# Attention products of two heads side by side on TensorE, in a fused cross-attention and expert kernel

**Trace summary.** How to read it: one execution, slowest core, us unless ns; L and a number is a source line. 1 busy time by engine, 2 the same in 40 slices (tenths; PEclk the granted TensorE clock), 3 DMA queues, 4 the chain that set the end, 5 groups by cost and what they waited for, 6 DMA issues and landing times. The chain is left out here.

```text
span 332.1 us, 6219 instructions
## 1 busy us (share of the span) xinstructions
PE 280.5 (84%) x1914; PEld 196.5 (59%) x1914; DVE 210.5 (63%) x547; ACT 122.2 (37%) x290; POOL 164.8 (50%) x341
## 2 busy tenths in 40 slices
PE   1668966977999999999989979989999974899893
PEld 1423463722766766766656757757676842499892
DVE  3878634465374884975884875795875665266551
ACT  1022104125245447437336317335335411244330
POOL 8589514122425426427626615616427374157675
PEclk9999965585699999999999979999999996999999
DMA  8910040111001011012011011101000024233320
GB/s 267 383 46 1 2 112 0 44 51 33 2 25 40 2 34 33 2 32 64 4 33 56 10 34 28 38 24 51 25 2 32 3 107 178 64 106 93 89 70 18
DMA packets 19167, 18.59 MB, mean 56 GB/s; under 512 B 2736, under 2 KB 16560, under 8 KB 19008
## 3 DMA queue, kind: packets, MB, share of 16 engines
q1 hardware_dynamic: 15744, 10.22, 11.0%
q10 hardware_dynamic: 2016, 4.83, 4.1%
q0 software_dynamic: 1376, 3.16, 2.8%
HBM read 8.77 MB, written 5.34 MB: 42 GB/s over the span
## 5 line engine op out<-in xcount | busy, mean ns | idle before, releaser
L632 POOL TENSOR_SCALAR_AFFINE_SELECT arena<-arena 128x256 f32<-128x256 f32 x128 | 51.5, 429 | 96.1 <-ACT arena L514 96.0
L794 PE MATMUL PS<-arena,vst 128*128 128x256 f32 x256 | 82.1, 403 | 1.6 <-POOL arena L632 1.6
L514 ACT ACTIVATE arena<-PS 128x768 f32<-128x768 f32 x64 | 51.8, 810 | 63.2 <-PE PS L780 62.9
L1174 DVE TENSOR_REDUCE mx<-PS 128x4 f32<-128x1024 f32 (+1 forms) x48 | 58.7, 1222 | 23.7 <-PE PS L815 22.6
L796 PEld LDWEIGHTS PS<-arena,vst 128*128 128x128 f32 x256 | 49.8, 195 | 7.1
L796 PE MATMUL PS<-arena,vst 128*128 128x128 f32 x256 | 50.2, 278 | 0.0
L794 PEld LDWEIGHTS PS<-arena,vst 128*128 128x128 f32 x256 | 39.8, 194 | 9.1 <-issue 5.2
L1160 DVE RECIPROCAL iv<-avs 64x128 f32<-64x128 f32 x32 | 30.1, 944 | 23.1 <-ACT avs L532 21.5
L1087 PE MATMUL PS<-second,vst 128*128 x152 | 31.8, 297 | 0.0
L812 PE MATMUL PS<-ks,qs 32*128 32x256 f16 (+1 forms) x256 | 19.7, 254 | 8.8 <-DVE mx L1174 7.0
L750 POOL DMA_INDIRECT out<-vst,where x19 | 18.8, 992 | 14.5 <-DVE vst L1440 10.0
(11 more groups left out here) (195 smaller groups left out, 480.9 us busy)
## 6 DMA issues: line engine op xcount, KB each, us to landing
vst<-sorted_rows SPq DMA_DIRECT2D x19, 128.5 KB
qs<-parts SPq DMA_DIRECT2D x64, 32.0 KB
ks<-parts SPq DMA_DIRECT2D x60, 32.0 KB
sorted_rows<-blank SPq DMA_DIRECT2D x4, 385.5 KB, 3.7
w<-pack ACTq DMA_DIRECT2D x1, 1040.5 KB, 9.6
X<-x SPq DMA_DIRECT2D x4, 256.0 KB, 8.6
second<-pack ACTq DMA_DIRECT2D x4, 256.0 KB, 10.4
w<-pack ACTq DMA_DIRECT2D x1, 674.0 KB, 7.4
```

Of the source, the lines that this page charges most:

```text
L514: act.activation(probs[:, u % RING, :].rearrange("p (j c) -> p j c", j=2), EX[u % 2], ACT.Exp, scale=SCALE).then_inc(exp_ok, 1)
L632: pool.affine_select(out=blocks, in_=blocks, compare_op=ALU.is_ge, fill=0.0, base=0, pattern=[[0, 2], [1, P]], channel_multiplier=-1).then ...
L794: pe.matmul(out, vst[:, par, 0, h, :], probs[:, u % RING, (T + P) * j:(T + P) * j + T], start=(h % 8 == 0), stop=False, skip_group_check=True)
L1174: dve.tensor_reduce(mx[:, par, of_tile, 2 * slot:2 * slot + 2 * heads].rearrange("p (m j) -> p m j", j=2), max_banks(b, v).rearrange("p j ...
```

**Timings so far.**

| what | value |
|---|---|
| median of 3 runs | 335.28 us |
| the profiled execution | 334.21 us |
| its span in the profile | 332.1 us |
| busy TensorE / VectorE / ScalarE / GpSimd | 280.5 / 210.5 / 122.2 / 164.8 us |
| `weigh`, 256-column products (L794) | 82.1 us busy |
| `weigh`, 128-column products (L796) | 50.2 us busy |
| row maxima (L1174, VectorE) | 58.7 us busy |
| reciprocals of the sums (L1160, VectorE) | 30.1 us busy |

**Task.**

```python
# x: (8, 256, 128), ctx: (8, 64, 128), float32
x = x + xattn(layernorm(x), ctx)      # rfft of queries and keys, product summed over heads, irfft,
                                      # top 11 delays, softmax, values gathered by delay, @ Wo
y = layernorm(x)
y = y + mla_attention(rmsnorm(y))     # 16 heads of 8, latent of 64, rope, causal softmax over 256 tokens
y = y + moe(rmsnorm(y))               # the best of 4 experts, 128 -> 512 -> 128
x = x + y

# inside mla_attention
scores = einsum('bhqd,bhkd->bhqk', q, k) / sqrt(8)
attn = softmax(where(causal, scores, -inf))
out = einsum('bhqk,bhkd->bhqd', attn, v)
```

**Modification.** In `weigh` a head's stationary operand has 64 columns in place of 128, and its output covers 64 partitions: the first head of a unit writes partitions 0 to 63, the second 64 to 127. For each block of keys the two heads' products stand one behind the other. Numerators and sums now lie in blocks of 32 partitions; after the copy of the bank to SBUF, ScalarE copies them with eight 32x256 copies into `denom` and `numer`, and VectorE makes two 128x128 reciprocals and two products per batch in place of four of 64x128 each. The output projection of a batch (`finish`) stands a unit later. The columns of the query and key weights are put in another order once.

In the first stage the transform of the tokens goes by halves of the batches, in banks of 256 columns (L951 and L1255 before). The keys of batches 0 and 1 stand ahead of the first maxima, and two fewer warming products stand there.

```diff
-        vst = sb("vst", [P, 2, TT, H, P])
+        vst = sb("vst", [P, 2, TT, H, SIDE])          # SIDE = 64
 def weigh(pe, b, par, u):
-            for j in range(2):
-                h = 2 * u + j
-                out = weighted(b)[:, h // 8]
-                pe.matmul(out, vst[:, par, 0, h, :], probs[:, u % RING, (T + P) * j:(T + P) * j + T], start=(h % 8 == 0),
-                          stop=False, skip_group_check=True)
-                ins = pe.matmul(out[:, P:T], vst[:, par, 1, h, :], probs[:, u % RING, (T + P) * j + T:(T + P) * (j + 1)],
-                                start=False, stop=(h % 8 == 7), skip_group_check=True)
+            for key, (at, first, last) in enumerate(((0, 0, T), (P, T, T + P))):
+                for j in range(2):
+                    h = 8 * (u // 4) + 4 * j + u % 4
+                    ins = pe.matmul(weighted(b)[SIDE * j:SIDE * j + SIDE, u // 4, at:T], vst[:, par, key, h, :],
+                                    probs[:, u % RING, (T + P) * j + first:(T + P) * j + last],
+                                    start=(u % 4 == 0 and key == 0), stop=(u % 4 == 3 and key == 1),
+                                    skip_group_check=True)
 # ScalarE
+        def side_copies(act, a, row, of_rows):
+            for n, columns in of_rows:
+                for j in range(2):
+                    at = 64 * n + 32 * j
+                    act.activation(a[at:at + 32, :], columns[SIDE * j + row:SIDE * j + row + 32, :], ACT.Copy).then_inc(
+                        parts_in, 1)
+                    if u in (2, 3) and has(i - 1) and has(i):
+                        if u == 2:
+                            act.wait_ge(av_sb, i)
+                            wait(act, attn_ok, 2 * (i - 1))
+                        side_copies(act, (denom, numer)[u - 2], (32, 0)[u - 2], ((0, avs[:, 0:T]), (1, avs[:, T:2 * T])))
 # VectorE
-            dve.reciprocal(rec[:, P * c:P * c + P], avs[P // 2:P, P * c:P * c + P]).then_inc(rec_ok, 1)
+            dve.wait_ge(parts_in, 8 * b + 4)
+            dve.reciprocal(denom[:, P * c:P * c + P], denom[:, P * c:P * c + P]).then_inc(rec_ok, 1)
-            dve.tensor_tensor(attnT[64 * n:64 * n + 64, at:at + P], avs[0:P // 2, P * c:P * c + P],
-                              rec[:, P * c:P * c + P], ALU.mult).then_inc(attn_ok, 1)
+            dve.tensor_tensor(attnT[:, of], numer[:, of], denom[:, of], ALU.mult).then_inc(attn_ok, 1)
 # TensorE, first stage
-            for par in range(2):
-                for f in range(2):
+            for half in range(2):
+                pe.wait_ge(xn_ok, NT // 2 * (half + 1))
+                for n in range(4):
+                    par, f = n // 2, n % 2
+                    if half == 1:
+                        pe.wait_ge(kdft_sb, n + 1)
                     for h in range(TT):
-                        pe.wait_ge(xn_ok, NT)
-                        ins = pe.matmul(PS[:, 2 * par + f, :].rearrange("p (a b) -> p a b", b=P),
+                        ins = pe.matmul(PS[:, 4 * half + n, 0:2 * P].rearrange("p (a b) -> p a b", b=P),
                                         fx[:, h, P * f:P * f + P],
...
-WARM_MAXIMA = 3
+WARM_MAXIMA = 1
             keep_warm(WARM_MAXIMA, 3)
+            pe.wait_ge(latT_sb, 2)
+            keys(pe, 1)
```

More of the change, by code:

```diff
@@ L55 @@
 CHOICES = 7
+SIDE = P // 2
 RING3 = 4
@@ L130, in build @@
         latT = sb("latT", [L, T])
-        vst = sb("vst", [P, 2, TT, H, P])
+        vst = sb("vst", [P, 2, TT, H, SIDE])
+        wq = sb("wq", [P, 2 * P])
+        wk = sb("wk", [P, 2 * P])
         qs = sb("qs", [ODD + SROWS, STACKS, H // 2, T], F16)
@@ L140, in build @@
         avs = sb("avs", [P, 2 * T])
-        rec = iv[0:P // 2].rearrange("p a t -> p (a t)")
+        numer = sb("numer", [P, T])
+        denom = sb("denom", [P, T])
         attnT = sb("attnT", [P, T])
@@ L146, in blocks @@
         def blocks(a, first):
-            return bass.AP(a.tensor, a.offset + first, [list(a.ap[0]), [P * H // 2, 2 * TT], [P + DH, H // 2], [1, DH]])
+            return bass.AP(a.tensor, a.offset + first, [list(a.ap[0]), [4 * SIDE, 4 * TT], [SIDE + DH, H // 4], [1, DH]])
         MISC = PS[:, 7, :]
@@ L257, in build @@
             "rec_ok", "attn_ok", "fin_pe", "x2_ok", "vst_ok"))
-        av_sb, nbias_ok = sem("av_sb"), sem("nbias_ok")
+        av_sb, parts_in, nbias_ok = sem("av_sb"), sem("parts_in"), sem("nbias_ok")
         gate_pe, gate_sb, ratio_ok, early_ok = sem("gate_pe"), sem("gate_sb"), sem("ratio_ok"), sem("early_ok")
@@ L459, in values_back @@
             wait(act, av_pe, UNITS * (b - 1))
-            act.activation(blocks(vst[:, par], 0), MISC[:, 0:T].rearrange("p (n h d) -> p n h d", n=2 * TT, h=H // 2),
+            act.activation(blocks(vst[:, par], 0), MISC[:, 0:T].rearrange("p (n h d) -> p n h d", n=4 * TT, h=H // 4),
                            ACT.Copy).then_inc(v_sb, 1)
@@ L503, in _ @@
             stack(act, 0, 1, 2, 4)
+            latent_turned(act, 1)
+            high_half(act, 1, 0, q_sum, q_hi)
             values_back(act, 0, 0)
-            high_half(act, 1, 0, q_sum, q_hi)
-            latent_turned(act, 1)
+            high_half(act, 1, 1, k_sum, k_hi)
             normed(act, 1)
@@ L530, in _ @@
                         act.wait_ge(av_pe, UNITS * (b + 1))
-                        wait(act, attn_ok, 4 * b)
+                        wait(act, parts_in, 8 * b)
                         act.activation(avs[:], AV, ACT.Copy).then_inc(av_sb, 1)
@@ L535, in _ @@
                         act.wait_ge(av_pe, UNITS * B)
-                        act.activation(avs[:, T:2 * T], weighted(B - 1)[:, 1], ACT.Copy).then_inc(av_sb, 1)
+                        side_copies(act, denom, 32, ((1, weighted(B - 1)[:, 1]),))
+                        side_copies(act, numer, 0, ((1, weighted(B - 1)[:, 1]),))
                         act.wait_ge(sums_pe, 1)
@@ L545, in _ @@
                         high_half(act, i + 2, 0, q_sum, q_hi)
-                    if falls(i, u, -1, 3):
-                        high_half(act, 1, 1, k_sum, k_hi)
                     if u == 4 and has(i) and has(i + 2):
@@ L569, in _ @@
                         act.wait_ge(av_pe, UNITS * (B - 1) + UNITS // 2)
-                        act.wait_ge(attn_ok, 4 * (B - 1))
-                        act.activation(avs[:, 0:T], weighted(B - 1)[:, 0], ACT.Copy).then_inc(av_sb, 1)
+                        act.wait_ge(attn_ok, 2 * (B - 1))
+                        side_copies(act, denom, 32, ((0, weighted(B - 1)[:, 0]),))
+                        side_copies(act, numer, 0, ((0, weighted(B - 1)[:, 0]),))
             def high_features(s, par):
@@ L651, in _ @@
             for n in range(2):
-                pool.memset(blocks(vst[:, n], P // 2), 1.0).then_inc(vst_ok, 1)
+                pool.memset(blocks(vst[:, n], SIDE // 2), 1.0).then_inc(vst_ok, 1)
             for c in range(4):
@@ L828, in finish @@
         def finish(pe, b):
-            pe.wait_ge(attn_ok, 4 * b + 4)
+            pe.wait_ge(attn_ok, 2 * b + 2 if has(b + 1) else 2 * b + 4)
             bank_free(pe)
@@ L888, in queries @@
                 bank_free(pe)
-            pe.matmul(q_bank(b)[:, 0:T], w2[:, WQ:WQ + P], hT[:], start=True, stop=True)
-            pe.matmul(q_bank(b)[:, T:2 * T], w2[:, WQR:WQR + P], hT[:], start=True, stop=True).then_inc(q_pe, 1)
+            pe.matmul(q_bank(b)[:, 0:T], wq[:, 0:P], hT[:], start=True, stop=True)
+            pe.matmul(q_bank(b)[:, T:2 * T], wq[:, P:2 * P], hT[:], start=True, stop=True).then_inc(q_pe, 1)
             if b > 1:
@@ L909, in keys @@
                 bank_free(pe)
-            pe.matmul(k_bank(b)[:, 0:T], w2[0:L, WUK:WUK + P], latT[:], start=True, stop=True)
-            pe.matmul(k_bank(b)[:, T:2 * T], w2[0:L, WUKR:WUKR + P], latT[:], start=True,
+            pe.matmul(k_bank(b)[:, 0:T], wk[0:L, 0:P], latT[:], start=True, stop=True)
+            pe.matmul(k_bank(b)[:, T:2 * T], wk[0:L, P:2 * P], latT[:], start=True,
                       stop=True).then_inc(k_pe, 1)
@@ L946, in _ @@
             pe.wait_ge(fx_in, 16)
-            for par in range(2):
-                for f in range(2):
+            for half in range(2):
[4 more added lines that the diff above has]
+                        pe.wait_ge(kdft_sb, n + 1)
                     for h in range(TT):
-                        pe.wait_ge(xn_ok, NT)
-                        ins = pe.matmul(PS[:, 2 * par + f, :].rearrange("p (a b) -> p a b", b=P),
+                        ins = pe.matmul(PS[:, 4 * half + n, 0:2 * P].rearrange("p (a b) -> p a b", b=P),
                                         fx[:, h, P * f:P * f + P],
-                                        XN[:].rearrange("p (a c h) d -> p c h a d", c=2, h=2)[:, par, h],
+                                        XN[:].rearrange("p (a c h) d -> p c h a d", c=2, h=2)[
+                                            :, par, h, 2 * half:2 * half + 2],
                                         start=(h == 0), stop=(h == TT - 1))
```

(84 more changed lines are left out.)

**Forecast.** The prediction took TensorE to bound the attention, busy 22.46 us in a batch of about 24. From 335.3 us it took 26 us over eight batches and 2 us at the start, giving 307 us, range 294 to 324.

**Effect.** The changed kernel took 342.52 us (median of 4 runs, 337.98 to 348.33), the kernel before 333.81 us beside it (4 runs, 332.32 to 335.38). The prediction was 307 us. The runs of the changed kernel differ from each other by up to 3%, and the mean granted clock goes with them, from 0.804 in the shortest to 0.769 in the longest. The profile is of a run of 340.98 us.

What follows compares the result with a forecast made beforehand.

Steps and rivals of the forecast that it cites:

- the two heads' products overlap: Attention products with the values: column halves overlap partially, saving 0.42 to 0.65 us a unit, 3.4 to 5.2 us a batch.
- the work per batch: Attention, batches of about 24 us: after the change TensorE has 17 to 19 us a batch and VectorE 16.
- the gain per batch: Attention: nearly equal engines wait for each other, so only 3 to 3.5 us a batch count, 26 us over eight.
- the first of these waits: Attention: TensorE waits above all for row maxima on VectorE, 1.22 us each, six to a batch.
- the sum: Whole kernel: 335.3 us less 26 in the attention and 2 at the start gives 307 us.
- the gain at the start: First stage: the 7.10 us token transform starts half earlier and two warming products go, 2 us saved.
- The way to the other side that was named: Attention: column halves don't overlap and ScalarE copies delay exponentials 0.2 us a unit, giving 340 us; slower by over 1%: 0.05.

**Why the prediction was wrong.**

**Failed, and the main cause of the slowdown: the output projection was moved to just ahead of the turned row maxima, which share its PSUM bank.** The prediction had no term for this part of the change; it took the move for neutral. TensorE works in order, and there it waits 0.7 to 1.8 us in each of six batches until VectorE, busy with a row maximum and a low half, has emptied the bank. Put alone into the kernel before, this move made it 15.5 us slower (351.1 against 335.6 us). With the projection alone put back into its old place, the changed kernel went from 342.5 down to 333.5 us, level with the kernel before (333.4). In two further kernels a product of zeros with 256 columns, work without use, stood behind the products of each unit and held the clock up (0.90 and 0.91); there the move cost the same 9 us (341.7 us with it, 332.7 without, the kernel before at 333.4 and 335.6 beside them).

**Right in size, wrong in its reason: the two heads' products overlap.** The estimate was a saving of 0.42 to 0.65 us a unit, by an overlap that is only partial, since each float32 product is two instructions in a fixed order. The eight instructions of a unit took 0.87 us at full clock in place of 1.46, which is 0.59 us less. The overlap is not partial: the two heads' matching instructions begin 0.01 us apart, in pairs (at most 0.04 us in any unit). They did so too in a trial kernel in which one head's products all stood ahead of the other's (0.88 us a unit). That a product is shorter for its 64 output columns alone does not explain it, as a float32 turn with 64 output columns and 128 streamed ones, alone in the kernel before, starts 0.22 us ahead of the next product. A 128-column product with 128 output columns took the same time there (161.64 to 161.86 us):

```profile
163.86 0.38 PE L900 MATMUL PS<-ident,latn 128*64 128x128 f32 x2 [0.27 <-DVE rope L1103]
164.08 0.38 PE L794 MATMUL PS<-arena,vst 128*128 128x256 f32 x1
```

The Trainium skill, "TensorE: Matmul & The Clock Gate", section "Part 3: Packing small matmuls — row/col tiling", gives column tiles of 32 columns a measured speedup of 2.38 for three; the trace agrees that column tiles overlap, here with a factor of 1.7 (1.46 to 0.87 us) for two tiles of 64 in float32.

**Right: the work per batch.** A batch takes about 24 us, and TensorE was expected to have 17 to 19 us of work per batch, VectorE 16. With the projection in its old place and at full clock it was 18.1 and 18.4 us, VectorE 15.2 and 16.4.

**Too large: the gain per batch.** The prediction counted 3 to 3.5 us a batch. With the projection in its old place two batches at full clock took 21.5 and 22.1 us, the kernel before 23.9: a gain of 2.4 and 1.8 us. TensorE's idle time in such a batch rose from 1.1 us to 3.4 and 3.7, so about half of the 4.4 to 4.8 us that it no longer works went into waits for the other engines. The prediction named the row maxima as the first of these waits. In the two batches together they were 1.5 us of 7.2; 4.5 us were waits for the one PSUM bank that projection, turned maxima, keys, values and latents fill in turn, and the shorter products cover less of them. At full clock this term would have been some 17 us for eight batches and not 26, an estimate from these two.

**Failed: the sum took every TensorE duration at full clock.** The rows that it summed had a clock of 1.00, and the prediction carried that over to a kernel that works less; it had no term for the clock. With the shorter products TensorE ran more of the stage at 1.2 GHz: the clock of the attention was 0.96 before, 0.77 in the changed kernel, and 0.82 with the projection in its old place, where a batch at 0.54 took 31.4 us, more than 9 us above one at full clock. How much the clock took is seen by adding work: with the projection in its old place, 27.5 us of products of zeros (256 columns a unit) brought the clock back to 0.96 and left the time at 332.7 us, where it was 333.5 without them. Of the 27.5 us that the attention has less without the zeros, TensorE's busy time shows only 16.2 (174.0 to 157.8), as the other 11.3 went to the half clock, and its idle time grew by 15.4 (8.4 to 23.8). As an estimate, the 333.4 us of the kernel before, less the 17 us above and 1 us at the start, are 315 us, and the kernel with the projection in its old place took 333.5; the 18 us between them went to the lower clock and to the waits of the later batches, for masks above all (6.5 us in the whole attention, 1.1 in the kernel before); no run parts the two. Next to nothing was left of the gain.

**Too large: the gain at the start.** The prediction gave 2 us to it. Transforming the tokens in halves brought the product for the mean correlation forward by 1.85 us (31.28 to 29.43 us). VectorE then reordered the query and key weights, and copied that product's result at 32.74 us, as late as before (32.78). The keys of batch 1 ahead of the first maxima and two fewer warming products left 0.9 us at the first scores (79.5 to 78.6 us), and 1.7 us in the trace of the kernel with the projection in its old place (77.8 us). The clock stood at 0.50 from 68 to 92 us, and before the change from 72 to 89.

**The way to the other side that was named did not happen.** It was that the column halves don't overlap and ScalarE delays the exponentials. The halves overlap. ScalarE, though busy 25.8 us longer in the attention, is far from full (112 of 191 us), and the waits that make 6.6 of TensorE's 7.2 us of idle time in the two batches at full clock hold none for an exponential or its mask. Over the whole attention, with the projection in its old place, TensorE did wait those 6.5 us for GpSimd's masks, all of it outside these two batches. In the one of these waits that was followed back, at 175.35 us, the exponential (174.22 us) stood ahead of the small copies (175.05 us), not behind them. That the time came near the 340 us of that way has another cause, the moved projection.

What stays open: what exactly the clock follows. It fell within 1.5 us of three of the waits of 1.77 us, but also with the projection in its old place, where the longest waits are others. With the projection there, products of zeros of 128 columns a unit did not hold it (0.83 to 0.87, with 340.2 us), 256 columns did (0.91). Whether the half width of the new products matters to the clock beside their length was not tried; putting the heads one after the other in the program was meant to lengthen the products and did not. And why the changed order of the heads in the program changed nothing is not known either.

**What to carry to other kernels.**

When TensorE is shared by many small stages in a fixed order, look at which PSUM bank each stage fills and who must empty it before the next: two users of a bank side by side in the order cost the whole round trip of the emptying engine, 1.5 us a batch here, while a unit of other work between them hid it. Here a saving on TensorE was worth less than its length, although TensorE was the busiest engine: take off the waits that appear, and find out what clock is granted at the new load before counting on it, for instance by adding work without use to a trial kernel and seeing whether the time rises at all.

**What was not expected of the hardware.**

- Two float32 products in the two column halves began 0.01 us apart, whether they stood next to one another in the program or with two other products of the first head between them.
- At the half level the clock stayed down long under load: for 19 us from 120 us on, with TensorE busy for 18.54 of them.
- Adding 27.5 us of TensorE work to a 333.5 us kernel left it at 332.7 us, and half of that work made it 340.2 us (334.6 to 345.9): the time was not monotonic in the work.
- Runs of one kernel differed by up to 3% with the mean clock (337.98 us at 0.804, 348.33 us at 0.769), while with the larger product of zeros they agreed within 0.8%.
